# Mamba-style mixer with a routed expert layer: dt enters through the exponent, and x leaves PSUM by a ScalarE copy

## What was changed

exp(cs[l] - cs[s]) * dt[s] becomes exp(cs[l] - (cs[s] - ln dt[s])): the negated ln dt goes into the matmul of the differences as three bf16 rows per head. x is copied out of PSUM without a factor, by ScalarE. The banks are freed on two semaphores, misc_free by VectorE and x_taken by ScalarE.

```diff
-ROWS = HEAD_ROW[1] + 2 * NPART
+ROWS = HEAD_ROW[1] + 3 * NPART
+TURNS = 2 * BATCH
+TINY = 1e-37
...
-PIECES = 3 + 2 * NPART
+CS_PIECES = 3 + 2 * NPART
+PIECES = CS_PIECES + 2 * NPART - 1
...
-                    sp.dma_start(cs_s[b % 2][r + NPART:r + 2 * NPART, :, :, :], cs_s_rows[b, i, :, p, :, :]) \
+                    sp.dma_start(cs_s[b % 2][r + NPART:r + 3 * NPART, :, :, :], cs_s_rows[b, i, :, p, :, :]) \
...
             def misc_wait(g, kind, b):
-                pe.wait_ge(misc_free, misc_no(g, kind, b) + 1)
+                i = (LAST_AT if isinstance(g, int) and g == GROUPS - 1 else MISC_AT)[(kind, b)]
+                if i >= 2:
+                    if uses(g)[i - 2][0][0] == "x":
+                        pe.wait_ge(x_taken, turned(g, i - 2))
+                    else:
+                        pe.wait_ge(misc_free, freed(g, i - 2))
+                elif not (isinstance(g, int) and g == 0):
+                    pe.wait_ge(misc_free, (MISCS - TURNS) * g - 1 + i)
...
                 b, p = q // PAIRS, q % PAIRS
+                if p == 0:
+                    pe.wait_ge(x_taken, TURNS * g + 2 * (b + 1))
                 pe.wait_ge(mix_done, QS * g + q + 2)
...
             pe.wait_ge(v_step, DT_STEPS)
-            for t in range(NTT // 2):
-                mm = pe.transpose(yps[0][:, t * P:(t + 1) * P], dt_T[:, t * P:(t + 1) * P], ident[:, :])
-            mm.then_inc(dt_ps, 1)
...
+            def copy_x(g, b, c):
+
+                act.wait_ge(misc_ready, misc_no(g, f"x{c}", b) + 1)
+                if b > 0 or not (isinstance(g, int) and g == 0):
+                    act.wait_ge(y_ready, QS * g + MIXES + PAIRS * (b - 1))
+                act.activation(xdt[b % 2][:, c, :], misc_bank(g, f"x{c}", b)[:, :], ACT.Copy).then_inc(x_taken, 1)
+
+            def copies(g, beside):
+                for what, b in beside:
+                    if what in ("x0", "x1"):
+                        copy_x(g, b, int(what[1]))
+
             def silus_and_gates(n, k):
 
                 for u in range(GATE_U):
+                    if u == GATE_U - 1:
+                        copy_x(n, 0, 0)
+                        copy_x(n, 0, 1)
                     gate_unit(n, u)
...
                     if q >= 1:
                         oldest_taps(q - 1)
+                        copies(g, BESIDE[q - 1])
...
+                    if i == 0:
+                        act.wait_ge(v_step, DT_STEPS)
+                        act.activation(sp_abs, dt_T, ACT.Ln).then_inc(a_step, 1)
...
+            copy_x(0, 0, 0)
+            copy_x(0, 0, 1)
             split_hi(1, 0)
...
-            def take_x(g, b, c):
-
-                dve.wait_ge(misc_ready, misc_no(g, f"x{c}", b) + 1)
-                src = misc_bank(g, f"x{c}", b)[:, :].rearrange("p (h c) -> p h c", h=HG)
-                h0 = bass.ds(HG * g, HG) if not isinstance(g, int) else slice(HG * g, HG * g + HG)
-                dts = dt_tok[:, 2 * b + c, h0].unsqueeze(2).to_broadcast([P, HG, HD])
-                dve.tensor_tensor(xdt[b % 2][:, c, :].rearrange("p (h c) -> p h c", h=HG), src, dts,
-                                  ALU.mult).then_inc(misc_free, 1)
...
-            chain(dve.tensor_tensor(dt_T, dt_T, sp_abs, ALU.add))
+            chain(dve.scalar_tensor_tensor(out=dt_T, in0=dt_T, scalar=TINY, in1=sp_abs, op0=ALU.add, op1=ALU.add))
...
                 if i == 0:
-                    counted(dve.tensor_scalar(abar, dt_T, neg_a[:, :], STEP_MAX, ALU.mult, ALU.min))
+                    dve.wait_ge(a_step, 6)
+                    counted(dve.tensor_scalar(cs1, sp_abs, -1.0, STEP_MAX, ALU.mult, ALU.add))
+                    dve.wait_ge(v_step, steps[0])
+                    counted(dve.scalar_tensor_tensor(out=abar, in0=dt_T, scalar=neg_a[:, :], in1=cs1,
+                                                     op0=ALU.mult, op1=ALU.min))
...
+                elif i >= CS_PIECES:
+                    part = (i - CS_PIECES) // 2
+                    own = neg_s[:, :, NPART + part, :]
+                    if (i - CS_PIECES) % 2 == 0:
+                        counted(dve.tensor_scalar(own, ln_dt, -1.0, None, ALU.mult))
+                    else:
+                        counted(dve.tensor_tensor(ln_dt, ln_dt, own, ALU.add))
...
             for u in range(CONV_U):
                 taps(0, 0, u)
-                for i in (2 * u, 2 * u + 1):
-                    if i < PIECES:
-                        cs_piece(i)
-                if 2 * u == PIECES + 1:
-                    assert steps[0] == CS_STEPS, steps[0]
-                    dve.wait_ge(dt_ps, 3)
-                    counted(dve.tensor_copy(dt_tok[:, :, :].rearrange("p (s t) h -> p t s h", s=2),
-                                            yps[0][:, :].rearrange("p (t s h) -> p t s h", t=NTT // 2, s=2)))
+                for i in range(3 * u, min(3 * u + 3, PIECES)):
+                    cs_piece(i)
```

More of the change, by code:

```diff
@@ L95 @@
 IN_SBUF, ON_ACT = ROOTS[0][1], ROOTS[1][1]
-SQ_STEPS, MAX_STEPS, DT_STEPS, SIM_STEPS, CS_STEPS = 3, 4, 5, 8, 24
+SQ_STEPS, MAX_STEPS, DT_STEPS, SIM_STEPS, CS_STEPS = 3, 4, 5, 8, 30
 V_SEQ, V_NORM, V_EXP, V_ROUTE = 2, 3, 17, 21
-PIECES = 3 + 2 * NPART
+CS_PIECES = 3 + 2 * NPART
+PIECES = CS_PIECES + 2 * NPART - 1
 FIRST_UNITS = [4, 5, 12, 6, 13, 7, 14, 8, 15, 9, 16, 10, 17, 11, 18, 19]
@@ L120, in bass_mixer_moe_kernel @@
         cs_l_dram = nc.dram_tensor("cs_l_dram", (BATCH, NPART, 2, HEADS // 2, BLK), BF16, kind="Internal").ap()
-        cs_s_dram = nc.dram_tensor("cs_s_dram", (BATCH, NPART, HEADS, SEQ), BF16, kind="Internal").ap()
+        cs_s_dram = nc.dram_tensor("cs_s_dram", (BATCH, 2 * NPART, HEADS, SEQ), BF16, kind="Internal").ap()
         x_hi = sb("x_hi", [P, KT, TOK], F32R)
@@ L145, in bass_mixer_moe_kernel @@
         acc = sb("acc", [P, NTT, DM])
-        dt_tok = sb("dt_tok", [P, NTT, HEADS])
         ident = sb("ident", [P, P])
@@ L184, in bass_mixer_moe_kernel @@
             .bitcast(BF16).rearrange("h (b k l) -> h b k l", b=2, k=NPART)
-        neg_s = mix_all[:, :, :].rearrange("h k c -> h (k c)")[:, 0:2 * NPART * SEQ // 2] \
-            .bitcast(BF16).rearrange("h (b k l) -> h b k l", b=2, k=NPART)
+        neg_s = mix_all[:, :, :].rearrange("h k c -> h (k c)")[:, 0:2 * 2 * NPART * SEQ // 2] \
+            .bitcast(BF16).rearrange("h (b k l) -> h b k l", b=2, k=2 * NPART)
         x_raw = conv[0][:, (CONV_T - KT) * TOK:CONV_T * TOK].rearrange("p (k t) -> p k t", k=KT)
@@ L241, in bass_mixer_moe_kernel @@
         misc_free = sem("misc_free")
+        x_taken = sem("x_taken")
         l_ready = sem("l_ready")
@@ L292, in ready_count, with uses, freed, turned @@
             return UNITS * n + u + 1
+        def uses(g):
+            return LAST_MISC if isinstance(g, int) and g == GROUPS - 1 else MISC
+        def freed(g, i):
+            return (MISCS - TURNS) * g + sum(kind[0] != "x" for kind, _ in uses(g)[0:i + 1])
+        def turned(g, i):
+            return TURNS * g + sum(kind[0] == "x" for kind, _ in uses(g)[0:i + 1])
+        def free_no(g, kind, b):
+            return freed(g, (LAST_AT if isinstance(g, int) and g == GROUPS - 1 else MISC_AT)[(kind, b)])
         def unit_bank(n, u):
@@ L927, in last_step @@
                     act.activation(mix_all[:, q % MIXES, :], pair_banks(), ACT.Exp, scale=-1.0).then_inc(exp_done, 1)
+                    if q >= 1:
+                        copies(g, LAST_BESIDE[q - 1])
                     if q == 7:
@@ L1047, in mixing @@
                 if q % PAIRS == 0:
-                    dve.wait_ge(misc_free, misc_no(g, "s", b) + 3)
+                    dve.wait_ge(misc_free, free_no(g, "s", b))
                 dve.wait_ge(exp_done, QS * g + q + 1)
@@ L1081, in take @@
                 for what, b in beside:
-                    if what in ("x0", "x1"):
-                        take_x(g, b, int(what[1]))
-                    elif what == "s":
+                    if what == "s":
                         take_score(g, b)
@@ L1189, in open_group @@
             def open_group(g):
-                take_x(g, 0, 0)
-                take_x(g, 0, 1)
                 take_score(g, 0)
-            dve.memset(var[0][:, :], 0.0).then_inc(misc_free, 2)
+            dve.memset(var[0][:, :], 0.0)
             dve.memset(bns[:, :, :], 0.0).then_inc(acc_done, BATCH)
@@ L1207, in _ @@
             for i, r in enumerate(HEAD_ROW):
-                dve.memset(cs_l[0][r:r + 2 * NPART, :, :, i, :], 1.0).then_inc(rows_zero, 1)
+                dve.memset(cs_l[0][r:r + 3 * NPART, :, :, i, :], 1.0).then_inc(rows_zero, 1)
             dve.wait_ge(mask_step, 3)
@@ L1242, in _ @@
             rest2v = rest2.rearrange("h (b l) -> h b l", b=2)
+            ln_dt = sp_abs.rearrange("h (b l) -> h b l", b=2)
             def counted(ins):
@@ L1274, in _ @@
                 taps(0, 0, u)
-                for i in (2 * u, 2 * u + 1):
-                    if i < PIECES:
-                        cs_piece(i)
-                if 2 * u == PIECES + 1:
```

(11 more changed lines are left out.)

## What the kernel has to compute

```python
# x: (4, 256, 256); 64 heads of 64 channels, 8 groups, state 128
proj = einsum('bld,pd->blp', x, W_in)            # gate | hbc | dt
hbc  = silu(causal_conv4(hbc) + conv_b)          # -> x, B, C
A    = -exp(A_log)
dt   = softplus(dt + dt_bias)
Abar = dt * A                                    # per token and head
Lmat = exp(segsum(Abar))                         # exp(cs[l] - cs[s]), s <= l
xdt  = x * dt[..., None]
scores = einsum('l n, s n -> l s', C, B)         # per group
Y    = (scores * Lmat) @ xdt + D * x
g    = Y * silu(gate); g = g * rsqrt(mean(g*g) + 1e-5) * norm_weight
out  = g @ W_out.T
```

## Where the time went without the edit

| | |
|---|---|
| median of 3 runs | 689.54 us (687.52 to 693.67) |
| profiled execution | 687.96 us, span 686.2 us |
| TensorE matmul busy | 611.1 us (89%) |
| TensorE weight load busy | 431.1 us (63%) |
| VectorE busy | 465.6 us (68%) |
| ScalarE busy | 395.8 us (58%) |
| GpSimd busy | 402.8 us (59%) |
| chain that ended last | PE 54%, DVE 30%, issue 9%, ACT 3%, POOL 2% |
| take of x by VectorE (xdt) | 64 instructions, 42.9 us, 681 ns each |

### One profiled run, no edit

How to read it: one execution, slowest core, us unless ns; L and a number is a source line. 1 busy time by engine, 2 the same in 40 slices (tenths; PEclk the granted TensorE clock), 3 DMA queues, 4 the chain that set the end, 5 groups by cost and what they waited for, 6 DMA issues and landing times.

```text
span 686.2 us, 10809 instructions
## 1 busy us (share of the span) xinstructions
PE 611.1 (89%) x3500; PEld 431.1 (63%) x3500; DVE 465.6 (68%) x761; ACT 395.8 (58%) x532; POOL 402.8 (59%) x272
## 2 busy tenths in 40 slices
PE   3767989999998989999998989999999899898966
PEld 1545557865686557865686557855687567765835
DVE  6874996279743996289734996289726985288535
ACT  3766754776375754776376645676477554634312
POOL 2744786649771786649671896558763986113401
PEclk9999999999999999999999999999999999999969
DMA  8220300003000300003000300002001003700001
GB/s 264 99 62 0 111 5 2 1 4 110 3 3 3 113 3 3 0 4 110 3 3 3 113 3 3 1 19 96 3 1 33 3 3 84 163 5 1 1 1 61
DMA packets 12696, 25.81 MB, mean 38 GB/s; under 512 B 6164, under 2 KB 9620, under 8 KB 11360
## 3 DMA queue, kind: packets, MB, share of 16 engines
q1 hardware_dynamic: 12352, 23.77, 11.5%
q10 hardware_dynamic: 288, 1.31, 0.5%
HBM read 22.21 MB, written 2.03 MB: 35 GB/s over the span
## 4 chain that ended last, share of the span: by engine, by line
PE 54%; DVE 30%; issue 9%; ACT 3%; POOL 2%; DMA 1%; DVEq 1%; SPq 0%; POOLq 0%; ACTq 0%
PE proj L458 16%; PE misc L549 15%; DVE mix_all L1050 8%; DVE conv L1021 8%; DVE y_all L1059 4%; PE lmat L458 4%; DVE xdt L1036 3%; PE yps L520 3%; PE yps L515 3%; PE misc L474 2%; PE proj L581 2%; DVE score L1041 1%; PE lmat L499 1%; DMA alog<-a_log 1%; PE misc L530 1%
## 5 line engine op out<-in xcount | busy, mean ns | idle before, releaser
L1413 POOL TENSOR_TENSOR conv<-conv,shifted 128x506 f32<-128x506 f32 x96 | 160.2, 1672 | 121.7 <-DVE conv L1021 121.7
L1050 DVE TENSOR_TENSOR mix_all<-mix_all,score 128x768 f32<-128x768 f32 x112 | 134.4, 1200 | 53.3 <-ACT mix_all L878 52.6
L458 PE MATMUL proj<-x_hi,w_hi 128*128 128x512 f32 x264 | 117.0, 443 | 21.1 <-DVE conv L1021 19.5
L878 ACT ACTIVATE mix_all<-lmat 128x768 f32<-128x768 f32 x112 | 90.4, 807 | 63.7 <-PE lmat L501 63.2
L1021 DVE SCALAR_TENSOR_TENSOR conv<-proj,taps,conv 128x510 f32<-128x510 f32 (+1 forms) x152 | 112.6, 741 | 5.2 <-ACT shifted L845 2.4
L549 PE MATMUL misc<-wo_nw,y_all 128*128 128x256 f32 x448 | 104.4, 384 | 9.4 <-DVE score L1041 9.4
L458 PE MATMUL proj<-x_hi,w_lo 128*128 128x512 f32 x264 | 104.5, 396 | 0.0
L458 PE MATMUL proj<-x_lo,w_hi 128*128 128x512 f32 x264 | 103.9, 394 | 0.0
L834 ACT ACTIVATE conv<-proj,taps 128x512 f32<-128x512 f32 x76 | 59.1, 778 | 77.6 <-PE proj L458 77.2
L549 PEld LDWEIGHTS misc<-wo_nw,y_all 128*128 128x128 f32 x448 | 83.5, 190 | 26.1 <-DVE score L1041 12.6
L1421 POOL TENSOR_TENSOR y_all<-y_all,gate 128x1024 f32<-128x1024 f32 x31 | 73.3, 2364 | 36.9 <-DVE y_all L1059 36.9
(11 more groups left out here) (207 smaller groups left out, 953.1 us busy)
## 6 DMA issues: line engine op xcount, KB each, us to landing
w_raw<-w_in SPq DMA_DIRECT2D x7, 1280.0 KB, 5.5
wo_raw<-w_out SPq DMA_DIRECT2D x8, 512.0 KB, 5.8
conv<-w_v SPq DMA_DIRECT2D x4, 512.0 KB, 8.3
w_raw<-w_o SPq DMA_DIRECT2D x4, 512.0 KB, 16.0
w_raw<-w_in ACTq DMA_DIRECT2D x2, 640.0 KB, 8.2
conv<-xT SPq DMA_DIRECT2D x2, 512.0 KB, 7.8
acc<-x_rows SPq DMA_DIRECT2D x1, 1024.0 KB, 7.4
cs_l<-cs_l_dram SPq DMA_DIRECT2D x64, 9.0 KB
```

The source lines that it names most:

```text
L458: mm = pe.matmul(unit_bank(n, u), lhsT=w[:, j, k, :], rhs=x[:, k, half * HALF:(half + 1) * HALF], start=(i == 0), stop=(i == len(parts) - 1))
L878: act.activation(mix_all[:, q % MIXES, :], pair, ACT.Exp, scale=-1.0).then_inc(exp_done, 1)
L1050: dve.tensor_tensor(mix[q % MIXES][:, :, :, :], mix[q % MIXES][:, :, :, :], score[b % 2][:, :].rearrange("p (c l) -> p c l", c=3).unsqueez ...
L1413: pool.tensor_tensor(dst, dst, src, ALU.add).then_inc(conv_done, 1)
```

## Measured

New time over old: 1.0076, so slower.

The change made the kernel slightly slower: 694.5 us against 689.93, ratio 1.0076 (95% interval 1.0040 to 1.0112). Measured a second time, against other runs of the kernel before, the ratio was 1.0044 (1.0011 to 1.0077), with 692.34 us. The forecast was 678.5 us, range 670 to 688.

What follows compares the result with a forecast made beforehand. The prediction took TensorE and VectorE to limit the middle groups in turn, and VectorE the head. Its terms, -15.4 - 1.5 + 5 = -11.9 us, and one microsecond back for copies, gave 678.5 us, range 670 to 688.

Steps and rivals of the forecast that it cites:

- take of x: VectorE's multiplication of x in a middle group; four lie on the chain of waits, 0.60 us each, 2.4 us per group.
- What bounds the stretch: Middle groups, 307 to 329.89 us: chain on VectorE, busy 22.35 of 22.60 us; TensorE's idle 3.1 us caps the gain.
- 2.2 us for each of seven groups: Groups of steps: multiplications of x leaving VectorE's chain save 2.2 us in each of seven groups, 15.4 us.
- The head costs 5 us: Head, chain on VectorE: an added tensor_scalar, three negations and two subtractions cost 5.3 us, counted as 5 us.
- One microsecond for copies that hold something up: ScalarE's queue: copies of x that hold up a tap or an exponential cost 1 us in all.
- 1.5 us back in the last group: Last group: multiplications of x lie on the chain there too, so moving them off VectorE saves 1.5 us.
- The strongest way to the other side: ScalarE's copies delay taps and exponentials, TensorE waits, nothing is gained there and the head's cost stays: 695 us.

## Afterwards

### Why the prediction was wrong

The main cause: the forecast took 0.60 us off the chain for each take of x that left VectorE, and much of that time came back as waiting of VectorE for GpSimd. VectorE's product of exp and score reads both inputs from SBUF, and where a GpSimd instruction is ahead of it, it ends 0.8 us after that instruction does, however early it began. Over its 128 executions the time above its undisturbed 0.95 us grew from 32.5 us to 42.4 us. With GpSimd's gate multiplication cut to 8 columns the changed kernel took 676.6 and 676.8 us (two more executions, at a lower granted clock, 687.0 and 689.7), with its subtraction for w_lo (the low half of the next group's weights) cut to 8 columns 685.7 us, and whole 692.3 and 694.5 us. The second cause: the copies in ScalarE's queue cost time outside the groups, 3.2 us at the entry into the first group and, by comparing traces, about 1 us at each turn of the hardware loop, where the forecast had 1 us in all.

- **What bounds the stretch: half right.** The forecast had VectorE as the limit for 22.6 us of a group, and four takes on the chain there. They were on it. But of the six takes beside a group's steps only two shortened it outright, by 0.6 us each. One only let the product of step 6 start 0.60 us earlier behind the same GpSimd instruction (2.51 us instead of 1.92). One left the next exponential where it was, behind a unit of TensorE. The two ahead of the stretch let GpSimd's addition start 0.01 to 0.02 us before the product of step 2 in groups 1, 2, 3 and 5, where it took 2.05 to 2.07 us instead of 0.95.
- **2.2 us for each of seven groups: the step that failed.** The runs showed 1.1 to 1.2 us in groups 0 to 3 and 5, 2.25 in group 6, where the product of step 2 stayed ahead of GpSimd, and in group 4 of one trace a loss of 0.8 us from its step 0 to the start of group 5. The step read VectorE's busy time as work; a part of it was waiting.
- **A jump nobody priced.** With VectorE less loaded, GpSimd's w_lo subtraction and the product of step 4 can become ready within 0.1 us of each other. Where GpSimd is first, the product takes 3.7 us instead of 1.07, and the delay grows by about 3 us within two steps. By the end of the group 2.1 us of it are left (5.91 us late against 3.83 in the trace without it), as step 2 had been shorter there. It happened once in the first trace of the whole change, not at all in the second, three times in the trace with the copies alone, once each with ScalarE's rounding of the weights put first and with the gate multiplication cut (3.25 us), and not in those of the kernel before, of ln dt alone and with w_lo cut.
- **The head costs 5 us: right, in part by luck.** The first product came 5.03 us later, and with ln dt alone, VectorE copying x at its old places, the kernel took 695.1 us, ratio 1.0078, with 5.02 us of delay after the head. But the parts missed both ways: the two subtractions took 1.66 and 0.61 us on the chain, not 1.8 each; the three negations 0.42, 0.43 and 1.38 us, not 0.4 each; and the bound of abar 0.43 + 1.66 us instead of one more 0.48, while the scan behind it fell from 2.19 to 1.22 us.
- **One microsecond for copies that hold something up: too small.** Two copies of x were placed ahead of ScalarE's rounding of group 1's weights, and GpSimd's w_lo and TensorE's first unit wait for that. With the rounding put first the kernel took 689.7 us (ratio 0.9992), and the second product of group 0 came 4.96 us late instead of 8.13. At the two turns of the loop the delay moved by +0.2 and +2.1 us (second trace +0.25 and +2.25), with ln dt alone, which has no copies on ScalarE, by -1.1 and +1.2. That leaves 0.9 to 1.3 us at each to the copies. ScalarE's idle time at the turns grew from 2.2 to 4.4 us (second turn 2.5 to 4.7); why it did is open, and no kernel was run that moves the copies there.
- **1.5 us back in the last group: wrong in size and sign in one trace.** There the group lost 1.06 us, with a mean granted clock of 0.66 from 602 to 607 us; in the other it gained 0.5 us at a clock of 1.00. The clock's part is seen, its cause was not tried.
- **The strongest way to the other side**, ScalarE's copies holding up taps and exponentials so that a group's stretch gives nothing back, is not what happened inside the groups: the same copies are there in the kernels of 676.6 and 685.7 us, and alone they make the kernel faster (687.4 us, ratio 0.9944). At the entry a copy did hold up what stood behind it.

The sum, in the first trace, up to the 4.5 us between the spans: head +5.0, to step 3 of group 0 +2.0, gains of groups 0 to 3, 5 and 6 -7.8, two turns of the loop +0.2 and +2.1, group 4 from its step 1 on +1.0, last group and tail +1.9; together +4.4. The forecast's own sum was -10.9 us, 15.4 us away: 8.6 of them are in the seven groups, 2.3 at the turns, 1.0 at the entry beyond its one microsecond, and 3.4 in the last group and tail.

Two things stay open. The parts do not add: copies alone are worth 3.9 us and ln dt alone costs 5.4 us, by the ratios, which would make 1.5 us; the two together cost 3.0 and 5.2 us in the two measurements. The entry does not explain that, since it cost 3 us with the copies alone too. The other is the granted clock: between 66 and 640 us it stood at 0.50 for 3.4 us in all before the change, and for 13.6 and 10.2 us in the two traces after it. Had TensorE been the limit in all of that, it would have cost at most 5.1 and 3.4 us more (an estimate: half of the added time), at the entry, the turns, behind the 3.7 us product and in the last group. In groups 3 and 5 the clock was 1.00 both before and after, and they gained 1.1 us each, so it is not what kept the forecast gain from the groups.

### What to carry to other kernels

Before counting an instruction's time as saved, look at the next long instruction of that engine: if its durations vary (0.95, 1.07, 1.92 us for one shape), it may be waiting inside its busy time, and what is saved ahead of it may only lengthen the wait. Compare its end with the ends of GpSimd's instructions. A saved instruction can also let the other engine start first: 0.02 us decided over 1.1 us here. And when work moves to another engine's queue, look at what stands behind it there at every place, the entry into a loop too.

### What the runs showed of the hardware

- A VectorE tensor_tensor of 128x768 f32 with both inputs in SBUF took 0.95 us alone and up to 3.7 us beside GpSimd; wherever it took over 1.15 us (261 times in eight traces) it ended 0.80 to 0.83 us after GpSimd's instruction did. A lead of GpSimd of 0.01 to 0.04 us was enough. GpSimd waits likewise: its addition of 128x506 took 1.26 us where it was first and 1.93 us where the product stood 0.16 us ahead of it.
- Copying 128x512 f32 from PSUM took 0.68 us on VectorE, the same as multiplying it there by dt, and 0.60 us on ScalarE.
- Three more rows per head in the bf16 matmul of the differences (105 instead of 102 partitions) left the matmuls at 0.39 and 0.27 us.
